# Layer 0's expert rows: stored by slot with plain DMAs, gathered by slot for the mix

## What was changed

Layer 0's output rows go to DRAM in slot order: SP issues one plain DMA per tile, right after VectorE has written it, in place of POOL's scatter. `ye_d` of layer 0 has only the 39 tiles' rows. For the mix POOL gathers each sequence's rows by their slot numbers with four indirect DMAs of 128 rows (two choices, two halves) in place of SP's two plain loads: eight of them ahead of layer 1's first step, then one in each of the slots 0 to 3 of the steps 0 to 5. POOL's program waits for the last tile's output before it goes on to the clearing of layer 1's value tiles, as it did through its last scatter. The destination rows (three VectorE operations) are made in layer 1 only. Layer 1's own expert part is as before.

```diff
@@ -119,6 +119,11 @@
     return w.reshape(2, 2, 4, HD, C).transpose(0, 2, 1, 3, 4).reshape(C, C)
 
 
+def uses_of(r):
+
+    return (TILES - r + RING - 1) // RING
+
+
 LAYER0_TOTAL = {
     **dict.fromkeys(("x_t_ps", "h_t", "v_ps", "x_mid", "out_ps", "w_out", "o_t", "h_mul",
                      "h2_ps", "h2_t", "logits_ps", "logits", "qk_ps", "var", "rstd",
@@ -126,13 +131,13 @@
     **dict.fromkeys(("stats", "mv", "xh", "h_tok", "mix1_", "mixed"), 2 * NB),
     **dict.fromkeys(("x_t", "x_t_e_ps", "hidden_ps", "act_hid", "hid_t", "y_ps", "y_rows"), TILES),
     "w_now": 2 * TILES, "w2_now": 2 * TILES,
-    **{f"{way}{r}": 16 * ((TILES - r + RING - 1) // RING) for way in ("gathered", "scattered") for r in range(RING)},
-    **dict.fromkeys(("ranks_ps", "counts_ps", "total_b", "picked_b", "tiles_before_b", "src_row", "dst_row", "tile_exp",
+    **{f"gathered{r}": 16 * uses_of(r) for r in range(RING)},
+    **dict.fromkeys(("ranks_ps", "counts_ps", "total_b", "picked_b", "tiles_before_b", "src_row", "tile_exp",
                      "gap_exp", "weights"), 1),
     "gap": 4,
     "pv_": 4 * NB, "slot_ps": CHOICES * NT, "hot_lane": CHOICES * NT, "hot_vals": 2, "gb_bc": 16,
     **{f"mod_bc{r}": 16 * NB // 4 for r in range(4)},
-    "h_stored": 16 * NB // 2, "pair_in": 32 * NB // 2,
+    "h_stored": 16 * NB // 2, "pair_in": 64 * NB // 2,
 }
 
 
@@ -352,7 +357,7 @@
         parts_d = dram("parts_d", [2, 2, PARTS, 2, HD, H * T], BF16)
         mod_d = dram("mod_d", [P, C])
         h_d = [dram(f"h_d{l}", [TOK, C]) for l in range(2)]
-        ye_d = [dram(f"ye_d{l}", [CHOICES * TOK + TILES * P, C]) for l in range(2)]
+        ye_d = [dram("ye_d0", [TILES * P, C]), dram("ye_d1", [CHOICES * TOK + TILES * P, C])]
 
         def const(name):
             a, b = CONST_AT[name]
@@ -450,16 +455,11 @@
                           .then_inc(sem[f"stacked{l}_{b % 2}"], 16)
                         row += n * HD
 
-            def load_pair(l, b):
-
-                if b == 0:
-                    for r in range(RING):
-                        sp.wait_ge(sem[f"scattered{r}_{l}"],
-                                   base[f"scattered{r}_{l}"] + LAYER0_TOTAL[f"scattered{r}"])
-                at_least(sp, sem[f"mixed{l}"], 2 * cnt(b - 2), base[f"mixed{l}"])
-                src = ye_d[l][0:CHOICES * TOK, :].rearrange("(a b k p) c -> b p a k c", a=CHOICES, k=KT, p=P)[b]
-                for a in range(CHOICES):
-                    sp.dma_start(y_pair[:, b % 2, a], src[:, a]).then_inc(sem[f"pair_in{l}_{b % 2}"], 16)
+            def store_tiles():
+
+                for n in range(TILES):
+                    sp.wait_ge(sem["y_rows0"], n + 1)
+                    sp.dma_start(ye_d[0][n * P:(n + 1) * P, :], y_rows[:, n % RING, :]).then_inc(sem[f"tile_out{n % RING}"], 16)
 
             def mod_of(l, kinds, b):
 
@@ -502,13 +502,9 @@
             sp.wait_ge(sem["w_out0"], NB)
             sp.dma_start(w_proj[:, :], ins["w_proj1"]).then_inc(sem["w1_in"], 16)
 
+            store_tiles()
             for s in STEPS[1]:
                 b = stages(1, s)
-                if s == -1:
-                    load_pair(0, 0)
-                    load_pair(0, 1)
-                elif s + 2 < NB:
-                    load_pair(0, s + 2)
                 if b["mods"] is not None:
                     load_mod(1, b["mods"])
                 if b["logits"] is not None:
@@ -521,7 +517,7 @@
             ov = out.rearrange("b (k p) c -> p b k c", p=P)
 
             for r in range(RING):
-                sp.wait_ge(sem[f"scattered{r}_1"], base[f"scattered{r}_1"] + LAYER0_TOTAL[f"scattered{r}"])
+                sp.wait_ge(sem[f"scattered{r}_1"], 16 * uses_of(r))
             n = NT // LAST_LOADS
             src = ye_d[1][0:CHOICES * TOK, :].rearrange("(a h i p) c -> h p a i c", a=CHOICES, h=LAST_LOADS, p=P)
             for h in range(LAST_LOADS):
@@ -1157,10 +1153,11 @@
                 done(ve.scalar_tensor_tensor(out=src_f[:, :], in0=wrap[:, :], scalar=-1.0, in1=ident_all[:, :],
                                              op0=ALU.add, op1=ALU.add))
                 ve.tensor_scalar(src_row[:, :], src_f[:, :], 0.0, None, ALU.max).then_inc(sem[f"src_row{l}"], 1)
-                done(ve.tensor_scalar(empty[:, :], ident_all[:, :], 0.5, None, ALU.is_lt))
-                done(ve.tensor_tensor(empty_at[:, :], empty[:, :], const("trash"), ALU.mult))
-                ve.scalar_tensor_tensor(out=dst_row[:, :], in0=empty_at[:, :], scalar=-1.0, in1=ident_all[:, :],
-                                        op0=ALU.add, op1=ALU.add).then_inc(sem[f"dst_row{l}"], 1)
+                if l == 1:
+                    done(ve.tensor_scalar(empty[:, :], ident_all[:, :], 0.5, None, ALU.is_lt))
+                    done(ve.tensor_tensor(empty_at[:, :], empty[:, :], const("trash"), ALU.mult))
+                    ve.scalar_tensor_tensor(out=dst_row[:, :], in0=empty_at[:, :], scalar=-1.0, in1=ident_all[:, :],
+                                            op0=ALU.add, op1=ALU.add).then_inc(sem[f"dst_row{l}"], 1)
 
                 ve.wait_ge(sem[f"gap_exp{l}"], base[f"gap_exp{l}"] + 1)
                 done(ve.tensor_scalar(gap_den[:, :], gap_exp[:, :], 1.0, None, ALU.add))
@@ -1179,7 +1176,7 @@
                 def keep_rows(n, r, uses):
                     if l == 0:
                         ve.wait_ge(sem["w2_now0"], 2 * n + 2)
-                    at_least(ve, sem[f"scattered{r}_{l}"], 16 * uses, base[f"scattered{r}_{l}"])
+                    at_least(ve, sem[(f"tile_out{r}", f"scattered{r}_1")[l]], 16 * uses)
                     ve.wait_ge(sem[f"y_ps{l}"], base[f"y_ps{l}"] + n + 1)
                     if l == 0:
                         ve.tensor_tensor(y_rows[:, r, :], Y_ROWS[r % 2], b2_now[:, r % 2, :], ALU.add).then_inc(sem["y_rows0"], 1)
@@ -1471,7 +1468,7 @@
                 act.activation(gap_exp[:, :], gap[:, :], ACT.Exp).then_inc(sem[f"gap_exp{l}"], 1)
 
             def mix1(l, b):
-                act.wait_ge(sem[f"pair_in{l}_{b % 2}"], base[f"pair_in{l}_{b % 2}"] + 32 * (b // 2 + 1))
+                act.wait_ge(sem[f"pair_in{l}_{b % 2}"], base[f"pair_in{l}_{b % 2}"] + 64 * (b // 2 + 1))
                 act.wait_ge(sem[f"weights{l}"], base[f"weights{l}"] + 1)
                 for k in range(KT):
                     at_least(act, sem[f"mixed{l}"], 2 * (b - 1) + k + 1, base[f"mixed{l}"])
@@ -1662,11 +1659,27 @@
                     gp.wait_ge(sem[f"h_stored{l}_{r}"], base[f"h_stored{l}_{r}"] + 16 * (NB // 2))
                 for n in range(RING):
                     gather(n)
-                gp.wait_ge(sem[f"dst_row{l}"], base[f"dst_row{l}"] + 1)
+                if l == 1:
+                    gp.wait_ge(sem["dst_row1"], base["dst_row1"] + 1)
                 for n in range(TILES):
                     if n + RING < TILES:
                         gather(n + RING)
-                    scatter(n)
+                    if l == 1:
+                        scatter(n)
+                if l == 0:
+                    gp.wait_ge(sem["y_rows0"], TILES)
+
+            def gather_pair(b, i):
+
+                a, k = i // KT, i % KT
+                if b == 0 and i == 0:
+                    for r in range(RING):
+                        gp.wait_ge(sem[f"tile_out{r}"], 16 * uses_of(r))
+                at_least(gp, sem["mixed0"], 2 * cnt(b - 2))
+                gp.indirect_dma_start(out=y_pair[:, b % 2, a, k], out_offset=None, in_=ye_d[0],
+                                      in_offset=bass.IndirectOffsetOnAxis(
+                                          ap=slot_i[:, a * NT + b * KT + k:a * NT + b * KT + k + 1], axis=0))\
+                  .then_inc(sem[f"pair_in0_{b % 2}"], 16)
 
             def mix3(l, b):
                 if b == 0:
@@ -1688,10 +1701,15 @@
                 b = stages(1, s)
                 a, z, n = b["front"], b["back"], b["next"]
                 if s == -1:
+                    for c in range(2):
+                        for i in range(CHOICES * KT):
+                            gather_pair(c, i)
                     mix3(0, 0)
                     inverse_root(1, 0, 0)
                     mix3(0, 1)
                 for g in range(SLOTS):
+                    if g < CHOICES * KT and 0 <= s and s + 2 < NB:
+                        gather_pair(s + 2, g)
                     w, i = group_at(s, g, EXP_LEAD)
                     if w is not None and is_diagonal(i):
                         gp.wait_ge(sem["exped"], SLOTS * w + i + 1)
```

## The computation

```python
h = layernorm(x) * (1 + cb) + sb
gate_logits = h @ Wg                                    # (2048, 8)
weights, sel = top_k(gate_logits, 2)
weights = softmax(weights, axis=1)
out_e = relu(h @ W1[e] + b1[e]) @ W2[e] + b2[e]         # only picked (token, expert) pairs are needed
x = x + gb * sum_k weights[:, k] * out_e[sel[:, k]]
# then layer 1: adaLN, softmax attention in chunks of 256, a second expert part (silu gated)
```

## Baseline

| what | value |
|---|---|
| median of 3 runs | 645.88 us (640.76 to 649.86) |
| profiled execution, its own time | 640.38 us |
| span of the profiled execution | 638.5 us |
| mean granted TensorE clock | 0.859 |
| busy: PE / DVE / ACT / POOL | 488.9 / 379.9 / 267.9 / 302.5 us |
| layer 0's expert tiles, first to last scatter | 183.1 to 281.57 us |
| POOL busy of 25 us, from 225 us / from 375 us | 18.97 / 13.84 us |

### Its profile

The page is one execution under the profiler, slowest core; times in us unless marked ns, Lnnn a source line. Parts: engine busy times, 40 slices in busy tenths (PEclk is TensorE's granted clock), DMA queues, the critical chain, the costliest instruction groups (busy, mean ns, idle before and its releaser), DMA issues.

```text
span 638.5 us, 13005 instructions
## 1 busy us (share of the span) xinstructions
PE 488.9 (77%) x4413; PEld 368.4 (58%) x4413; DVE 379.9 (59%) x993; ACT 267.9 (42%) x706; POOL 302.5 (47%) x373
## 2 busy tenths in 40 slices
PE   5888888962298788743589999999951699999960
PEld 4555555641187787742234555555530499999950
DVE  4578887765845555435376788776128455455536
ACT  1433322201055555522024656656410366666623
POOL 3223334331357777763014465545431367676734
PEclk9899999995589999995567999999555599999985
DMA  7312322312011111222454554441001011111225
GB/s 219 120 51 63 71 74 74 79 55 66 8 37 52 52 51 51 50 63 82 121 145 114 140 140 130 137 128 38 9 17 33 22 39 52 43 53 48 51 61 163
DMA packets 54866, 47.87 MB, mean 75 GB/s; under 512 B 6608, under 2 KB 46672, under 8 KB 54800
## 3 DMA queue, kind: packets, MB, share of 16 engines
q1 hardware_dynamic: 35024, 24.72, 13.9%
q10 hardware_dynamic: 14784, 12.09, 6.6%
q0 software_dynamic: 4992, 10.23, 5.6%
HBM read 34.50 MB, written 11.47 MB: 72 GB/s over the span
## 4 chain that ended last, share of the span: by engine, by line
PE 42%; POOL 15%; DVE 14%; issue 12%; DMA 8%; SPq 4%; ACT 3%; ACTq 1%; DVEq 0%; POOLq 0%
PE bank L754 9%; PE pair L765 6%; POOL ye_d L1651 5%; POOL probs L1645 5%; PE pair L581 3%; PE bank L596 3%; PE pair L754 3%; PE bank L844 3%; PE bank L552 2%; PE pair L824 2%; DVE xh L937 2%; SPq L444 2%; DMA stack_k<-parts_d 2%; PE pair L811 2%; DMA parts_d<-parts 1%
## 5 line engine op out<-in xcount | busy, mean ns | idle before, releaser
L1651 POOL DMA_INDIRECT ye_d<-probs,dst_row x78 | 77.5, 993 | 48.7 <-DVE probs L1187 25.4
L754 PE MATMUL bank<-probs,stack_q 128*128 128x128 f32 x708 | 97.1, 284 | 1.8 <-ACT probs L1423 1.8
L1645 POOL DMA_INDIRECT probs<-h_d,src_row x78 | 77.5, 993 | 38.3 <-DVE src_row L1159 15.2
L754 PEld LDWEIGHTS bank<-probs,stack_q 128*128 128x128 f32 x708 | 88.6, 198 | 4.2 <-ACT probs L1423 3.2
L765 PE MATMUL pair<-qk,stack_k 128*128 128x128 f32 x624 | 85.0, 279 | 0.7 <-DVE stack_k L1195 0.6
L765 PEld LDWEIGHTS pair<-qk,stack_k 128*128 128x128 f32 x624 | 76.3, 193 | 2.3 <-issue 1.0
L1700 POOL TENSOR_SCALAR_AFFINE_SELECT probs<-probs 128x512 f32<-128x512 f32 x64 | 41.0, 643 | 56.5 <-ACT probs L1527 56.3
L1527 ACT ACTIVATE probs<-pair 128x512 f32<-128x512 f32 x96 | 56.6, 599 | 24.1 <-PE pair L824 19.4
L1174 DVE COPY qk<-W 128x512 f32 x78 | 33.9, 434 | 48.3 <-DVE probs L1185 26.7
L803 PE MATMUL pair<-stack_k,stack_q 48*128 48x256 bf16 (+1 forms) x256 | 42.5, 269 | 15.2 <-DMA stack_k<-parts_d 11.5
L1244 DVE TENSOR_REDUCE row_max<-pair 128x2 f32<-128x512 f32 x64 | 43.1, 684 | 17.1 <-PE pair L811 16.5
(11 more groups left out here) (207 smaller groups left out, 982.4 us busy)
## 6 DMA issues: line engine op xcount, KB each, us to landing
W<-in_w ACTq DMA_DIRECT2D x16, 256.0 KB, 3.6
mod_bc<-mod_d SPq DMA_DIRECT2D x16, 192.0 KB, 5.1
parts_d<-parts SPq DMA_DIRECT2D x8, 384.0 KB, 2.9
W_up<-in_up_w ACTq DMA_DIRECT2D x8, 256.0 KB, 4.2
h_d<-h_tok SPq DMA_DIRECT2D x16, 128.0 KB, 1.8
rot<-ye_d SPq DMA_DIRECT2D x16, 128.0 KB, 2.8
W<-in_gate_w ACTq DMA_DIRECT2D x8, 256.0 KB, 3.6
W<-in_down_w ACTq DMA_DIRECT2D x8, 256.0 KB, 5.6
```

What stands on the lines that cost most here:

```text
L754: i = pe.matmul(at[r % 2][:, k * P:(k + 1) * P], w_now[:, r % 2, which, k * P:(k + 1) * P], x_t[:, r % 2, :], start=True, stop=True)
L1645: gp.indirect_dma_start(out=x_rows[:, n % RING, :], out_offset=None, in_=h_d[l], in_offset=bass.IndirectOffsetOnAxis(ap=src_row[:, n:n + 1 ...
L1651: gp.indirect_dma_start(out=ye_d[l], out_offset=bass.IndirectOffsetOnAxis(ap=dst_row[:, n:n + 1], axis=0), in_=y_rows[:, n % RING, :], in_ ...
```

## Forecast, written ahead of the run

POOL's gather and scatter were taken to bound layer 0's expert tiles at 2.6 us each; -18 + 8 - 1 + 6 = -5 us took 645.9 us to about 641 us, range 631 to 650.

## On the chip

The kernel now needs 0.57% less time.

The changed kernel takes 642.9 us as the median of 41 runs (633.01 to 651.49) and the kernel before 641.48 us beside it (636.5 to 650.49); the ratio is 0.9943, with a 95% interval from 0.9915 to 0.997. The ratio leaves out the runs more than 1.5% above the fastest of their kernel (21 of the change's 41, 6 of the 41 before) and the medians leave out none, which is why the two medians lie the other way round. By the ratio the change is faster by about 0.6%, some 3.7 us; by the means of all 41 runs each, 641.99 us against 642.51 us, it is faster by 0.5 us, which the spread of the runs does not tell from nothing. The profiled execution took 632.85 us, less than any of the 41.

The account below looks back on a forecast made before the run.

Parts of the forecast that it names:

- The tile loop: Layer 0's expert tiles: without POOL's scatter a tile takes about 2.1 us, not 2.6; 18 us less over 38 tiles.
- The turn: From layer 0 to layer 1: eight gathers of 1.3 us follow POOL's clearing and delay the first mix product, 8 us lost.
- The steps: Steps 3 to 5, with both masks and gathers: four gathers crowd the first slots; 2 us lost per step, 6 in all.
- SP's queue: SP loses its pair loads between the stack loads of the first steps: 1 us gained.
- the sum of -5 us: Whole kernel: 18 us gained in the tiles, 8 lost entering layer 1, 1 gained on SP, 6 lost to crowded slots.

Follow-up runs that it names:

- plain loads in the steps: The change, but sequences 2 to 7 fed by SP's plain loads in slot order, the eight gathers at the turn kept: 629.93 us, ratio 0.988 against the kernel before.
- plain loads at the turn: The change, but sequences 0 and 1 fed by SP's plain loads in slot order, the gathers in the steps kept: 634.03 us, ratio 0.9855 against the kernel before.
- plain loads everywhere: The change's store by SP, but the mix fed by SP's plain loads in slot order, without gathers: 623.63 us against 641.42 for the kernel before, ratio 0.9717.

## Review

### Why the prediction was right

The change was said to shorten the time by about 5 us, to 641 us, and a ratio of 0.9943 (3.7 us less) and a median of 642.9 us were measured. The time hardly moved because POOL's work was moved and not removed: the tile loop became 18.5 us shorter, and the gathers for the mix, with a longer end, took back about 12.6 us. That the forecast of 641 us itself lies so near is partly luck: it was counted from 645.9 us, the median of three runs, and the kernel before took 641.48 us in the 41 runs beside the change.

**The tile loop.** The step said: POOL, with a gather and a scatter of 1.0 us each and 0.3 us behind each, sets 2.6 us a tile; without the scatter the other engines run at about 2.1 us, 18 us in all. Measured were 2.08 us a tile and 18.5 us. The limit had been read from one tile with 2.03 us between VectorE's ReLU groups, and that held. VectorE was not free of idle time there, as the step said: it idled 0.76 us behind its own output rows, as it still does in the change, but it waited for no transfer and not for POOL. The new limit is TensorE: 50.0 us busy of 50, from 42.1. With SP's store, and the mix fed by plain loads of unordered rows, the loop kept its whole gain (110.7 us, from 128.7 before) and the kernel took 623.63 us, ratio 0.9717. This is the main cause of the gain. SP's store takes 0.32 us of its queue where POOL's scatter took 0.99 us of POOL on average. The Trainium skill, "DMA: Bandwidth & Descriptors", section "SWDGE vs HWDGE vs iDMA", says that GpSimd computes the descriptors of its transfers with a program, while those issued from SP are made by hardware with a faster setup; the two durations agree with it.

**The turn.** The step said: eight gathers follow POOL's clearing one after another, 8 us lost. Measured were 7.1 us: a gather took 0.95 us and 0.30 us behind it, and the eight lasted 9.7 us, not 10.4. With plain loads for these two sequences alone, the turn fell from 23.7 to 16.0 us. The first sequence's rows were not there when its gathers' rows in the timeline ended: ScalarE's first mix, which waited for them, began 2.63 us after the start of the fourth gather, whose row shows 0.95 us. The Trainium skill, "Perfetto Trace Analysis", section "DMA Instruction — SWDGE (GPSIMD)", says that the profiler ends such a row when the descriptors are generated and not when the data have moved; this trace agrees.

**The steps.** The step said: gathers ahead of masks in the crowded first slots lose 2 us in each of three steps of layer 1's attention, 6 us. The 6 us were too much, and the mechanism was only a part of it. The attention as a whole grew by 2.4 us over the kernel before; with plain loads in the steps it took 181.4 us against 185.0, so the gathers there cost 3.6 us by that pair of traces. Most of it sits in one step, the last with gathers, which took 19.1 us against 16.8 before and 16.2 with plain loads. TensorE waits 3.0 us for masks there, as the step had it; but ScalarE also waits for the gathered rows to land, at the start and at the end of that step, 4.4 us in all against 1.0 us with plain loads, and the forecast had no such wait. Which of the two costs more is open. A trace without any gathers there also showed 186.1 us, with 13.7 us more at the lower clock, so these sizes hold for equal clocks only.

**SP's queue.** The step said: without SP's pair loads the second stack load comes 1 us earlier. SP's store of the second parts did begin right behind its stack loads (296.72 us), but the first store of parts took 3.49 us until the stack loads could begin instead of 2.94 us, and from POOL's work ahead of the first of these stores to that ahead of the third the change took 0.4 us more than the kernel before. The 1 us did not reach the path.

**What the sum did not have.** POOL's last instruction, a drain behind all its transfers, took 7.66 us instead of 5.05 us and ended last: 2.6 us more, or 2.9 us in the stretch from the last loads to the end. Why it is longer is not known. This cost took the place of what the steps did not cost, and so the sum of -5 us came out near the measured one by luck: the steps were put some 3 us too high, and the end was put at nothing.

The two first traces differ by 7.4 us, the means of two traces each by 5.8 us from routing on, the ratio stands for 3.7 us (1.9 to 5.5), and the means of all 41 runs differ by 0.5 us. What lies between is not settled. The stretch ahead of routing, unchanged by the change, ranged from 150.6 to 158.1 us in eight traces. And the change runs at a lower mean granted clock (median 0.833, against 0.856 before). Part of that is arithmetic, as the loop that became shorter ran at full clock; but among the change's own runs, too, the time goes with the clock, from 632.85 us at 0.852 to 651.49 us at 0.815. With TensorE given 14.0 us of added work at the turn the kernel took 639.74 us, ratio 0.9996, and the clock fell all the same, 4 us behind that work.

### What to carry to other kernels

POOL paid about 1.25 us of its own time for each indirect transfer that it issued here (0.95 us and 0.30 us behind it), so a loop with two of them per tile can be bound by issuing alone, and a store whose places are known in order belongs on another queue. When such work is moved and not removed, look at where it lands: in front of the first operation of the next stage (7.1 us here for eight gathers) or ahead of short operations that another engine waits for, and when its data land (ScalarE waited 4.4 us for them around one step). Read the new limit of a loop from a tile in which no engine waited for the work that goes.

### What the runs showed of the hardware

The drain that ends GpSimd's program is part of the time when it ends last. Its duration, from the traces' records of that instruction, and the indirect transfers of each kernel:

```
kernel                       indirect transfers   drain us   SP done   drain done
before                       156                  5.05       636.9     638.3
change                       149                  7.66       626.9     630.9
plain loads at the turn      141                  7.66       622.2     626.1
plain loads in the steps     125                  7.66       622.8     626.8
plain loads everywhere       117                  1.86       627.1     625.3
```

It does not go by the number of transfers: 156 took less than 125. The kernels with the mix's gathers all have 7.66 us, the one without gathers for the mix and without layer 0's scatters 1.86 us, off the path. What sets it between these was not tried and stays open.

The second thing is the stretch ahead of routing. In the second trace of the kernel before, the granted clock fell at 129.2 us, in the last steps of layer 0's attention, where 16 matmuls then took 1.92 us instead of 1.07; in the first it fell at 140.9 us, when almost all of TensorE's work there was over. The routing began at 157.8 us in the one and at 151.4 us in the other. The same program takes both courses, and the two traces differ by 6.4 us from there alone.
